# Six-layer decoder on eight cores: centring of the k v rows on GpSimd, x1 statistics read from PSUM, another set of filler products and another order of work

**Profile.** How to read it: one execution, slowest core, us unless ns; L and a number is a source line. 1 busy time by engine, 2 the same in 40 slices (tenths; PEclk the granted TensorE clock), 3 DMA queues, 4 the chain that set the end, 5 groups by cost and what they waited for, 6 DMA issues and landing times.

```text
span 152.8 us, 2516 instructions; the slowest of 8 cores (150.2 to 152.8 us)
## 1 busy us (share of the span) xinstructions
PE 143.1 (94%) x778; PEld 108.9 (71%) x778; DVE 116.7 (76%) x284; ACT 87.6 (57%) x244; POOL 60.0 (39%) x103
## 2 busy tenths in 40 slices
PE   7959999999989899999999999999999899999990
PEld 7948878986535668666676787877668798954870
DVE  0057459899999999899999989999989678842403
ACT  3045497999999989799896224235331244231410
POOL 2000507788399889989997001110001041110001
PEclk9999999999999999999999999999999999999999
DMA  2873039249499999300000069930000000000000
GB/s 68 179 253 128 4 56 269 110 45 227 99 285 328 307 283 383 122 0 2 0 2 0 4 211 279 399 142 0 0 4 2 0 0 0 4 0 0 0 0 34
DMA packets 9102, 16.16 MB, mean 106 GB/s; under 512 B 1025, under 2 KB 5889, under 8 KB 8706
## 3 DMA queue, kind: packets, MB, share of 16 engines
q1 hardware_dynamic: 9090, 16.02, 35.6%
HBM read 15.85 MB, written 0.16 MB: 105 GB/s over the span
## 4 chain that ended last, share of the span: by engine, by line
PE 48%; issue 15%; POOL 13%; DVE 9%; DMA 5%; ACT 5%; SPq 2%; POOLq 0%; DVEq 0%
PE work L665 10%; POOL scan_space L598 9%; PE dA L665 6%; DMA xT<-in_xT 5%; DVE scan_space L1299 5%; PE work L708 4%; PE h_bank L708 4%; ACT dA L1016 3%; PE h_bank L632 3%; PE y_bank L832 2%; PE dA L872 2%; PE y_bank L827 2%; PE work L688 2%; PE work L632 2%; SPq L511 2%
## 5 line engine op out<-in xcount | busy, mean ns | idle before, releaser
L1016 ACT ACTIVATE dA<-dts,a_neg 128x127 f32<-128x127 f32 x128 | 39.0, 355 | 1.6 <-DVE scan_space L1299 1.3
L598 POOL TENSOR_TENSOR scan_space<-du,scan_space 128x512 f32<-128x512 f32 x29 | 36.9, 1273 | 6.1 <-DMA scan_space<-b_dram 6.0
L1299 DVE TENSOR_TENSOR_SCAN scan_space<-dA,scan_space 128x512 f32<-128x512 f32 x32 | 38.0, 1211 | 1.3 <-ACT dA L1016 1.0
L551 POOL TENSOR_TENSOR roots<-means,mhalf 128x1 f32<-128x1 f32 x11 | 6.1, 550 | 56.0 <-DVE means L1082 56.0
L632 PE MATMUL h_bank<-ident,scan_space 128*128 128x128 f32 x108 | 16.3, 276 | 1.6 <-DVE acc L1314 1.1
L632 PEld LDWEIGHTS h_bank<-ident,scan_space 128*128 128x128 f32 x108 | 12.4, 141 | 6.7 <-DVE acc L1314 2.4
L832 PE MATMUL y_bank<-hc,ident 128*128 128x512 f32 x30 | 15.2, 600 | 0.1
L643 PE MATMUL work<-warmth 128*128 128x128 f32 x52 | 10.1, 357 | 1.0 <-POOL warmth L553 1.0
L643 PEld LDWEIGHTS work<-warmth 128*128 128x128 f32 x52 | 9.1, 261 | 2.3 <-issue 1.2
L1027 ACT ACTIVATE hc<-h_bank,c_cols 128x512 f32<-128x512 f32 x15 | 10.1, 671 | 0.1
L1197 DVE SCALAR_TENSOR_TENSOR cv<-work,channel,cv 128x128 f32<-128x128 f32 (+3 forms) x12 | 3.3, 340 | 7.8 <-ACT cv L951 7.8
(11 more groups left out here) (292 smaller groups left out, 298.3 us busy)
## 6 DMA issues: line engine op xcount, KB each, us to landing
wu<-in_wu SPq DMA_DIRECT2D x5, 352.0 KB, 11.0
scan_space<-b_dram SPq DMA_DIRECT2D x6, 256.0 KB, 5.7
wd<-in_wd SPq DMA_DIRECT2D x4, 384.0 KB, 11.4
wg<-in_wg SPq DMA_DIRECT2D x4, 352.0 KB, 10.8
scan_space<-in_wg SPq DMA_DIRECT2D x1, 1280.0 KB, 8.4
scan_space<-in_wu SPq DMA_DIRECT2D x1, 1280.0 KB, 10.9
scan_space<-in_wd SPq DMA_DIRECT2D x1, 1280.0 KB, 13.4
w_in<-in_w_in SPq DMA_DIRECT2D x2, 256.0 KB, 5.2
```

The source lines that it names most:

```text
L598: gp.tensor_tensor(tile, du[:, u], b_rows[:, u, k:k + 1, :].to_broadcast([P, ET, P]), ALU.mult).then_inc(s["dbu_ready"], 1)
L1016: last = A(dA[i % DA_RING][:, t, 1:P], dts[:, u, t, 1:P], ACT.Exp, scale=a_neg[:, t, k:k + 1])
L1299: V.tensor_tensor_scan(st[:, i % ST_RING].rearrange("p t l -> p (t l)"), dA[i % DA_RING].rearrange("p t l -> p (t l)"), dbu[:, i % DBU_RIN ...
```

**Old kernel.**

| | before |
|---|---|
| time, median of 3 runs | 154.42 us (153.53 to 154.97) |
| profiled execution: time, span of the slowest core | 154.6 us, 152.8 us (core 5) |
| spans of the other cores | 150.2 to 151.1 us |
| granted TensorE clock, each core | 0.996 to 1.0 |
| busy: PE, DVE, ACT, POOL | 143.1, 116.7, 87.6, 60.0 us |
| entries of WARM, products in all | 20, 66 |

**Task.**

```python
x = ln(x + mamba(x))                 # x1: conv, selective scan over time, 16 states, 512 channels
x = ln(x + softmax_attention(x, ctx))# x2: see below
x = ln(x + moe0(x))                  # x3: 8 experts of width 176, top 2, and a shared one of 352
x = ln(x + hgrn(x))                  # x4: gated recurrence over time
x = ln(x + graph(ctx, x))            # x5: top 76 of 256 similarities per row, symmetric
x = ln(x + moe1(x))                  # 8 experts of width 128, top 2, shared 256

def mamba(x):
    hidden, gate = split(x @ W_in)
    hidden = silu(conv(hidden) + bias)
    dt, B, C = split(hidden @ W_x)
    dts = softplus(dt @ W_dt + b_dt)
    state[t] = exp(dts * A) * state[t-1] + dts * B * hidden
    return ((C * state).sum(n) + hidden * D) * silu(gate) @ W_out

def softmax_attention(p, k_v):
    kv = k_v @ W_k.T + b_k
    sim = (p @ kv) @ kv.T / 16       # the kernel: p @ gram, gram = kv kv^T / 16, kv centred
    sim = ln(sim) * gamma + beta     # over the row
    return softmax(sim)
```

**Change tried.**

- The k v rows are centred by GpSimd: `kv = L * kv - kv_sum` in place of VectorE's `kv - kv_sum / L`; the factor L squared goes into the scale of the gram evacuation.
- x1 is still copied from PSUM to SBUF by ScalarE. VectorE's statistics and its scaled x1 now read the PSUM bank after that copy, and the bank is released by the scaling, not by the copy. The attention's last sum waits for that release.
- `WARM` has 14 entries and 49 products in place of 20 and 66. `dt` (2 and 3), `bb` (2), `kv` (2), `yT` (1) are gone; `cT` has 4 for 3, `hid0` 15 for 13, `hid1` 3 for 4, `x5T` 8 for 16, `ss` 1 for 2; `hf` of OWN (2), `sim` (1) and `G0_0` of HIST (1) are new; those at scan steps are 14 + 3 for 14 + 5 in all, at other steps.
- Orders of all engines and the list of banks are others. On TensorE the first `a` (queries and keys of the graph) now comes ahead of the `z` bias products.

```diff
 ORDER = {
     "pe": [
-        "qpqpqppppppappppa1psqassqsqsessesaseeseeseaaesgseqessqepseaa0sesesaga0sse0esss0aeesa0e0s0seesa0eee00",
-        "s00a00s0eea0s0aseaes00pseasea0s0010e1011011100a001010a1111a110111111aa110111a11111001a01a1pe11101111",
-        "111111111111111",
+        "ppppapppqpqpppqpaapqqsssqsqsseess1eas0eegssseeeesqasaesseseaeessseg0sp0sa0esse0es0esees00seea000000s",
+        "0aseeeaasa0s0es0s0ees0es0010a1a10101101a000a10a10111e11101a11a11111a1a1a110pa1aa1a11010e011110111111",
+        "11111111111111p",
     ],
...
-BANK = [int(c) for c in "2451270361012200120111221201220147256074765400142343014613717743150412314325657015637"]
+BANK = [int(c) for c in "7306457062072101021020020210212346107204650757631434715613273131271423610253737217420"]
 WARM = {
-    ('bb', 0): 2,
-    ('cT', 0): 3,
-    ('dt', 0): 2,
-    ('dt', 1): 3,
-    ('hid0', 0): 13,
-    ('hid1', 0): 4,
-    ('kv', 0): 2,
-    ('scan', 0, 1): 1,
-    ('scan', 0, 16): 3,
-    ('scan', 0, 4): 2,
-    ('scan', 0, 5): 5,
-    ('scan', 0, 7): 1,
-    ('scan', 0, 8): 1,
-    ('scan', 1, 1): 1,
-    ('scan', 1, 3): 1,
-    ('scan', 1, 6): 1,
-    ('scan', 1, 7): 2,
-    ('ss', 1): 2,
-    ('x5T', 1): 16,
-    ('yT', 0): 1,
+    ('G0_0', 0): 1,
+    ('cT', 0): 4,
+    ('hf', 1): 2,
+    ('hid0', 0): 15,
+    ('hid1', 0): 3,
+    ('scan', 0, 3): 1,
+    ('scan', 0, 4): 1,
+    ('scan', 0, 6): 2,
+    ('scan', 0, 7): 6,
+    ('scan', 0, 9): 1,
+    ('scan', 1, 1): 3,
+    ('sim', 0): 1,
+    ('ss', 1): 1,
+    ('x5T', 1): 8,
 }
...
+            if i == 1:
+                return su["x1_copied"][u], 1
...
+                if stage == "kv" and k == 0:
+
+                    pool.wait_ge(*read("kv", 0))
+                    gp.tensor_scalar(kv[:, :], kv[:, :], float(L), kv_sum[:, 0:1], ALU.mult, ALU.subtract).then_inc(s["kv_ready"], 1)
...
-                    evacuate("gram", 0, flat(gram[:, :, :]), scale=1.0 / 16)
+                    evacuate("gram", 0, flat(gram[:, :, :]), scale=1.0 / (16 * L * L))
...
-                    evacuate("mamba", u, rows(1, u), work_bank("mamba", u)[:, 0:H])
+                    act.wait_ge(*full("mamba", u))
+                    A(rows(1, u), work_bank("mamba", u)[:, 0:H], ACT.Copy).then_inc(su["x1_copied"][u], 1)
...
-                if stage == "kv" and k == 0:
-
-                    dve.wait_ge(*read("kv", 0))
-                    V.scalar_tensor_tensor(out=kv[:, :], in0=kv_sum[:, 0:1].to_broadcast([C, L]), scalar=-1.0 / L, in1=kv[:, :],
-                                           op0=ALU.mult, op1=ALU.add).then_inc(s["kv_ready"], 1)
...
-                    dve.wait_ge(*read("mamba", u))
-                    stats(rows(1, u), "out", 4, u)
+                    dve.wait_ge(su["x1_copied"][u], 1)
+                    stats(work_bank("mamba", u)[:, 0:H], "out", 4, u)
...
-                    mark(V.tensor_scalar(rows(2, u), rows(1, u), r1, shift[u][:, 0:1], ALU.mult, ALU.subtract))
+                    release(V.tensor_scalar(rows(2, u), work_bank("mamba", u)[:, 0:H], r1, shift[u][:, 0:1], ALU.mult, ALU.subtract),
+                            "mamba", u)
...
+                    dve.wait_ge(*read("mamba", u))
```

More of the change, by code:

```diff
@@ L133 @@
     "pe": [
-        "qpqpqppppppappppa1psqassqsqsessesaseeseeseaaesgseqessqepseaa0sesesaga0sse0esss0aeesa0e0s0seesa0eee00",
-        "s00a00s0eea0s0aseaes00pseasea0s0010e1011011100a001010a1111a110111111aa110111a11111001a01a1pe11101111",
-        "111111111111111",
+        "ppppapppqpqpppqpaapqqsssqsqsseess1eas0eegssseeeesqasaesseseaeessseg0sp0sa0esse0es0esees00seea000000s",
+        "0aseeeaasa0s0es0s0ees0es0010a1a10101101a000a10a10111e11101a11a11111a1a1a110pa1aa1a11010e011110111111",
+        "11111111111111p",
     ],
     "dve": [
-        "pppappppseqpqqppppppspaspssqesesaesaeseeqasqsqsseeeesseseesessges0esese0ss0e0e0ss0s0s00s0g0ese0e0ese",
-        "e0ss0esqese0e0e010001a0a10a11a1010s0011aa1a11aa111a11a1a1a1a1a1101a1a000a10111aa0101a1101001111a1111",
+        "pppeapppppqqpsppapapppspsqqsqesasqeesasesesseeqsseeseaseesessegeses00sssese00e0s0se0gq0s0ee0s0ss00ee",
+        "s0s0eseees00esee010a00aa10101101101aa1a101a11a111a011aaa1a1a1a111aa111a00010sa101a10a110100011111111",
         "111111111111111",
@@ L143 @@
     "act": [
-        "ppppppppsqaqpqpppaspqsaseseq0sseseseeqspseqees1sesseseseeqsagsseses0sse0s0eeees0gse0sea0e0a0s0saea00",
-        "eeaas000s0saa0aeses0a0001a1a101aps0a10aa00001a00110e10a111a111111a11011111111a11e100101111a1111a1111",
-        "01e111111111p11",
+        "ppppppspapqqpqqpppaaps0sqsesseesseeseqssqsseesseesessqseegassaees0ssee0eaa0se0ee0sseage000s0assae00e",
+        "a1e00saees0s00sea00es00a1110s00a1001a001a10110111111p110111aa01aa0e1111aa1111a100a011a11111111a111p1",
+        "1011111111111ep",
     ],
     "pool": [
-        "aessssaae0qeeeseessssspeseepesspessgssae1saa0ssapsseaaqsseeesesee00ee01ss00ee0ss0s0qpssa0eee00epe000",
-        "a000sps0e1p1a11p0111111111s1a0a00e1001p0a01a1aqa11110p010q1e10pp11a01q1p1101g111apa111111aap11111a11",
-        "10a1111q1q0a01a",
+        "eaepassessapasaessaaaeesesssss0easssaspseesaq1eee0ssssseaaeseseee0geps0e10epe0ss0e000p000asqsgpe0ep0",
+        "eqss00sp0eese1110110a1a0111110a11001011qa10a0p0a0ap1pa1110011pq11111q0100aaapa111e11ps01111111111ea1",
+        "111q011q1111p10",
     ],
 }
-BANK = [int(c) for c in "2451270361012200120111221201220147256074765400142343014613717743150412314325657015637"]
+BANK = [int(c) for c in "7306457062072101021020020210212346107204650757631434715613273131271423610253737217420"]
 WARM = {
-    ('bb', 0): 2,
-    ('cT', 0): 3,
-    ('dt', 0): 2,
-    ('dt', 1): 3,
-    ('hid0', 0): 13,
-    ('hid1', 0): 4,
-    ('kv', 0): 2,
-    ('scan', 0, 1): 1,
-    ('scan', 0, 16): 3,
-    ('scan', 0, 4): 2,
-    ('scan', 0, 5): 5,
-    ('scan', 0, 7): 1,
-    ('scan', 0, 8): 1,
-    ('scan', 1, 1): 1,
-    ('scan', 1, 3): 1,
-    ('scan', 1, 6): 1,
-    ('scan', 1, 7): 2,
-    ('ss', 1): 2,
-    ('x5T', 1): 16,
-    ('yT', 0): 1,
+    ('G0_0', 0): 1,
[12 more added lines that the diff above has]
+    ('x5T', 1): 8,
 }
@@ L412, in decoder @@
         s = {n: sem(n) for n in names}
-        per_unit = """gate_tanh yg_ready var_ready rstd_ready rows_ready att_max att_exp half_ready nmx_ready exr_ready gate0_tanh gate1_tanh gate0_silu
+        per_unit = """x1_copied gate_tanh yg_ready var_ready rstd_ready rows_ready att_max att_exp half_ready nmx_ready exr_ready gate0_tanh gate1_tanh gate0_silu
             first_read o_ready norm_ready""".split()
@@ L442, in row @@
                 return su["rows_ready"][u], 1
+            if i == 1:
+                return su["x1_copied"][u], 1
             if i in (3, 6):
                 return su["norm_ready"][u], (3, 6).index(i) + 1
-            return read({1: "mamba", 2: "att"}[i], u)
+            return read("att", u)
         def work_bank(n, u):
```

**Outcome.** The edit saved 1.2% of the run time.

The changed kernel takes 152.21 us (median; 151.51 to 153.08), the kernel before 154.45 us beside it (153.07 to 156.35): a ratio of 0.988, 95% interval 0.984 to 0.992. The medians are 2.2 us apart, where 1.7 us had been forecast; 152.21 lies in the range.

What follows compares the result with a forecast made beforehand. The front, then the scans (VectorE, ScalarE, GpSimd nearly full), then gapless TensorE were taken to set the end. 1.4 us in all plus 0.3 for the tail gave 1.7 us, 154.4 to 152.7, range 150.9 to 154.7.

Steps and rivals of the forecast that it cites:

- The front: Before the scans: two products on zeros ahead of the dt product go, query and key products move up; 0.4 to 0.8 us.
- the scans should start earlier: End of the front: with the dt product no longer held by products on zeros, scans start 0.4 to 0.8 us earlier.
- The scans: Scan stretch: k v centring (0.80 us) leaves full VectorE, GpSimd takes up a like amount; 0.3 to 0.5 us counted.
- reading x1 from PSUM leaves the same wait for ScalarE's copy; I count nothing: In the scans: VectorE reading x1 from PSUM still waits for ScalarE's copy, so no gain was counted.
- about ten products fewer: TensorE, front to gap before last expert layer: 0.23 us each, 2.3 us less, partly turning into waiting; 1.4 in all.
- The tail: Before the x5 transposes: 16 products on zeros hold TensorE past the rows' arrival; with 8, 0.3 us is gained.
- The clock: In the TensorE-bound stretch after the scans: the clock is granted in full; no term of the sum.
- the way to the other side: Scans or TensorE part: new orders put steps ahead of later operands; waits cost 3.5 us, giving 156.2; slower over 1%: 0.14.

**Why the prediction was right, and which of its steps were wrong.**

The main cause is the new code together with the new list of products on zeros; the new orders do not shorten the work. The figures for it are from cores with the full clock, from "hs", the first activations of HIST (the first half of the sequence, whose scans come first), to the end of VectorE's work. The kernel before takes 136.52 us there and the changed kernel 134.88. With the new code and the new zeros on the old orders it is 134.70 us, and the time is 152.36 us, beside 152.12 of the changed kernel on the same chip. With the new code alone it is 135.42, with the new zeros alone 136.00, with the new orders alone 138.45. The total of 1.7 us was forecast and 2.2 us came. The sum was close by luck, as several of its terms were off in both directions.

**The front: 0.4 to 0.8 us forecast, nothing came.** The forecast was that the dt product (the first one to read hs) would start earlier once its two products on zeros were gone, and the scans with it. The first half holds: it starts 1.1 to 1.3 us after hs, where it was 1.8 to 2.6. But hs to first scan is 9.85 us before (9.51 to 10.37 by core) and 9.89 after (9.88 to 10.13). The step that failed is "the scans should start earlier": ScalarE now evacuates c ahead of its first exponentials, and four products on zeros stand ahead of the transpose of c. With the new code and the new zeros on the old orders, where the exponentials come first, it is 8.93 us, the gain that was forecast. With the new orders but without those four products the first scan comes 0.54 us earlier and the end 0.94 us earlier, on cores that keep the clock.

**The scans: 0.3 to 0.5 us forecast for the k v rows, nothing for x1. The sizes were the other way round.** With the new code alone the kernel takes 125.91 us from the first scan to the end, for 126.66. Only 0.19 of this 0.75 us comes ahead of the stretch of x1; 0.57 comes within it. The step that failed is "reading x1 from PSUM leaves the same wait for ScalarE's copy; I count nothing". The wait is the same but the instruction is not: the scaling of x1 (128x256) took 1.10 us from SBUF beside a GpSimd instruction, 0.41 us from SBUF with GpSimd idle, and 0.54 us from PSUM, beside GpSimd or not. The row of 1.10 us stood in the trace of the kernel before. The Trainium skill, SBUF — State Buffer, section "SBUF: two separate sides", says that VectorE in a two-port mode and GpSimd take the shared pair of ports as an exclusive lock, for whole instructions. The trace agrees: the instruction of 1.10 us ended 0.15 us behind the GpSimd instruction that had started before it, on all 24 cores of the three kernels that have it. The 0.80 us of the k v rows, from which the forecast took its 0.3 to 0.5, was of the same kind: centring them took VectorE 0.42 us with GpSimd idle, and beside GpSimd it ended 0.28 us behind GpSimd's instruction. GpSimd takes 1.14 us for it. No run changed one of the two places alone; the split is by stretches of the trace.

**TensorE: about ten products fewer counted as at most 2.3 us less, with part of it turning into waiting.** The mechanism holds, and two sizes were off. Between the front and the gap ahead of the last expert layer the lists differ by eight products and not ten (the entries of `WARM` at scan steps hold 11 + 3 products after, for 13 + 5 before), nine fewer up to the first product of the hgrn block and one more behind it. And what they are worth depends on the orders, which the forecast did not see. With the old orders and the new code the time from the dt product to the first hgrn product is 104.84 us with the old list and 104.88 with the new one: all that nine products free turns into waiting. With the old orders and the old code it is even 0.45 us longer with the new list. With the new orders and the new code the same nine are worth 2.0 us in that stretch, and the whole list 3.45 us. The new orders need the new list: with the old one the kernel took 155.84 us, 1.2% more than the kernel before. They are not faster with it either, 134.88 for 134.70 us.

**The tail: 0.3 us forecast, 0.3 measured.** From the x5 rows (the input of the last expert layer) to the router product it is 1.54 us with 16 products on zeros ahead of the transposes, and 1.28 with eight. The new orders bring those rows 0.59 us earlier, counted from the sum of squares, by mixing the graph rows at another time, and lose about 1.1 us between the dt product and the hgrn block.

**The clock: taken as granted in full, which holds for the profiled execution and not for all.** This was no term of the sum. The time is that of the slowest of eight cores. A core that falls to half the clock for a stretch takes 1 to 3 us longer where TensorE sets the time. In the eight executions of the kernel before in which no core fell it took 153.95 us, in the fifteen of the changed kernel 152.05: 1.9 us, without the clock. That is 0.3 us less than the 2.24 between the medians of the result and 0.3 more than the 1.64 us of cores at full clock. The first 0.3 would be the share of the clock, though for the runs of the kernel before in that median the clocks were mostly not kept; the second 0.3 was not traced. Whether the changed kernel loses the clock less often is not shown. It did in 2 of 128 core executions and the kernel before in 33 of 184, but 30 of those were on a chip on which the changed kernel never ran; on the one chip on which both were counted it is 2 of 32 beside 3 of 40. The lateness of the loads on one core of the kernel before (the products for its own rows of hidden started at 11.65 us, at 8.3 to 9.7 on the others) is a candidate for it. That the list of zeros matters for the clock was measured on one chip: the changed kernel lost it in 2 of 32 core executions, and with the old list in 17 of 32. The new orders with the old list fell at the same place, 42 to 48 us, on six of eight cores with the old code on the other chip and on four of eight with the new code. Without the four products ahead of the transpose of c it was 25 of 48 on the other chip, where the kernel before had 30 of 144, and though cores at full clock were 0.94 us faster, the ratio to the kernel before was 0.993 and not better than the changed kernel's 0.988. Of the way to the other side that the prediction named, orders that cost more than is gained, this much occurs: the new orders alone cost 1.9 us on cores at full clock and 1.7% in time (157.66 us), and 0.9 to 1.5 us of that lie ahead of the first scan.

**What to carry to other kernels.**

Look for one instruction with two durations in the profile: where a SBUF to SBUF instruction of VectorE takes 1.10 us at one place and 0.41 at another, see what GpSimd does beside it, and whether the operand is still in PSUM. A product on zeros is neither free nor a plain cost: it costs its full time where TensorE is the bound, nothing where it fills a wait, and can pay where it keeps the clock; judge it by the granted clock of all cores over many executions on one and the same chip, as one profile may show none of the losses and chips differ. Orders, filler and placement of work have to be measured together, since here the new orders alone were 1.7% slower and part of a kernel 1.2% faster.

**What the runs showed of the hardware that was not expected.**

- The granted clock fell to one half (1.2 of 2.4 GHz) after short idle times: with the new code and zeros on the old orders, 1.30 us idle ahead of the x5 transposes (128.0 to 129.3 us) was followed by 131 to 134 us at 0.50 on two of eight cores; in the changed kernel with the old zeros, TensorE busy for 1.05 of 3 us was followed by 43 to 46 us at half the clock on four of eight. The other cores had idle times like these (one was busy for 0.71 of the same 3 us) and kept the clock, so the same program falls or does not from core to core.
- The Trainium skill, TensorE: Matmul & The Clock Gate, Part 1, says that the gate knows two levels, 1.2 and 2.4 GHz. These stretches agree: 0.50 or 1.00, with means between only where a window spans a change.
- A core at half the clock reads as busier: TensorE 6.00 of 6 us with 27 matmuls, beside 5.11 with 39 on a core at full clock.
- Beside GpSimd, VectorE's scaling of x1 from SBUF ended 0.15 us behind GpSimd's instruction whenever it had started, on 24 of 24 cores, and its centring of k and v 0.28 us behind, on 18 of 18; with the operand in PSUM GpSimd made no difference (0.54 us).
- GpSimd's tensor_scalar on 64x256 took 1.14 us, about as long as its 128x512 product of two tensors at 1.27.
